# Twenty warm-up products instead of six ahead of a fused graph network kernel

## The diff under test

One number in the list of TensorE's steps: the warm-up issues 20 products of zeros instead of 6. They still wait only for the zeros, which VectorE writes first.

```diff
 PE_ORDER = """
-warm:6 zT:0/0 zT:1/1 o1:0/2 o1:1/3 m:0/4 s2:0/5 ...
+warm:20 zT:0/0 zT:1/1 o1:0/2 o1:1/3 m:0/4 s2:0/5 ...
```

More of the change, by code:

```diff
@@ L40 @@
 PE_ORDER = """
-warm:6 zT:0/0 zT:1/1 o1:0/2 o1:1/3 m:0/4 s2:0/5 zT:2/6 o2:0/7 s2:1/0 o1:2/1 o2:1/2 zT:3/3 s3:0/5 s2:2/6 o1:3/0 x1:0/7
+warm:20 zT:0/0 zT:1/1 o1:0/2 o1:1/3 m:0/4 s2:0/5 zT:2/6 o2:0/7 s2:1/0 o1:2/1 o2:1/2 zT:3/3 s3:0/5 s2:2/6 o1:3/0 x1:0/7
 m:1 o2:2/1 s3:1/3 s2:3/2 x1:1/5 s3:2/0 h2T:0/6 o2:3/7 x1:2/1 t:0/3 s3:3/4 h2T:1/5 agg:0/2 x1:3/0 agg:1/6 v:0/7 v:1/1
```

## The program it belongs to

```python
h = jnp.maximum(_layernorm(x, axis=-1), 0.0)
x = x + _L0_gnn_ref(h, adj, W1, b1, W2, b2, W3, b3)   # _gcn_layer: adj @ (h @ W) + b, three times, relu between
h = jnp.maximum(_layernorm(x, axis=-1), 0.0)
x = x + _L1_gnn_ref(h, adj, nodemask, Wqk, Wv)
# _L1_gnn_ref:
q, k = jnp.split(X @ Wqk, 2, axis=-1)
v = X @ Wv
agg = jnp.einsum('bij,bjd->bid', adj, k * mask[:, :, None])
w = inv_scale * mask * jnp.einsum('bid,bid->bi', q, agg)
return jax.nn.softmax(w, axis=1)[:, :, None] * v
```

## Baseline

| | before |
|---|---|
| time, median of 3 runs | 63.63 us (63.46 to 64.03) |
| profiled execution: its own time | 63.4 us |
| profiled execution: span of the slowest core (core 3) | 61.6 us |
| spans of cores 0 to 7 | 60.3, 60.2, 58.8, 61.6, 59.5, 59.8, 59.3, 59.5 us |
| TensorE busy on core 3 | 53.5 us (87%) |
| VectorE, ScalarE, GpSimd busy | 42.5, 32.9, 27.6 us |
| share of TensorE in the chain that ended last | 77% |

### Its profile

One profiled execution on the slowest core, in us unless ns is written; L12 is line 12 of the kernel. 1 busy time (PEld: TensorE's weight loads), 2 busy tenths in 40 slices (PEclk: granted clock), 3 DMA queues, 4 the chain that ended last, 5 costly groups with the idle time before them and its releaser, 6 DMA issues.

```text
span 61.6 us, 1110 instructions; the slowest of 8 cores (58.8 to 61.6 us)
## 1 busy us (share of the span) xinstructions
PE 53.5 (87%) x388; PEld 49.5 (80%) x388; DVE 42.5 (69%) x122; ACT 32.9 (53%) x70; POOL 27.6 (45%) x33
## 2 busy tenths in 40 slices
PE   2950199999879999999999999999999999999920
PEld 0300199999659999999989997999999999999910
DVE  1059303594999972377497799898999897945950
ACT  5300863306437269752756259898699767462100
POOL 4004570619910944997947999376003100025000
PEclk9999999999999999999999999999999999999999
DMA  0796999982000000000000000000000000000484
GB/s 0 225 269 145 252 245 287 295 305 106 4 0 0 11 0 0 0 0 0 5 0 0 0 0 0 0 16 0 0 0 0 0 0 0 11 0 0 188 342 151
DMA packets 3029, 4.40 MB, mean 71 GB/s; under 512 B 464, under 2 KB 1360, under 8 KB 3024
## 3 DMA queue, kind: packets, MB, share of 16 engines
q1 hardware_dynamic: 3024, 4.33, 23.6%
HBM read 3.28 MB, written 1.05 MB: 70 GB/s over the span
## 4 chain that ended last, share of the span: by engine, by line
PE 77%; DMA 9%; DVE 6%; SPq 2%; ACT 1%; issue 1%; ACTq 0%
PE psum L522 55%; PE psum L553 9%; DMA aT<-in_adjT 9%; PE psum L591 6%; PE psum L619 3%; DVE feat_lo L428 3%; DVE feat_hi L424 2%; PE psum L542 1%; ACT feat L320 1%; SPq L212 1%; PE psum L663 1%; DVE x_pair L486 1%; SPq L221 1%; PE psum L657 0%; ACTq L318 0%
## 5 line engine op out<-in xcount | busy, mean ns | idle before, releaser
L304 ACT ACTIVATE h<-x_pair,shift,rstd 128x256 f32<-128x256 f32 x16 | 8.8, 598 | 8.6 <-DVE shift L411 8.6
L270 POOL TENSOR_TENSOR rstd<-ve,minus_half 128x2 f32<-128x2 f32 x8 | 6.4, 802 | 14.0 <-DVE ve L406 13.9
L553 PEld LDWEIGHTS psum<-aT,h 128*128 128x128 f32 x32 | 5.4, 261 | 4.7 <-DMA aT<-in_adjT 4.4
L553 PE MATMUL psum<-aT,h 128*128 128x128 f32 x32 | 6.0, 355 | 3.6 <-DMA aT<-in_adjT 3.5
L522 PE MATMUL psum<-w_hi,feat_hi 128*128 128x256 f32 x32 | 8.3, 292 | 0.2 <-DVE feat_hi L424 0.2
L522 PE MATMUL psum<-w_lo,feat_hi 128*128 128x256 f32 x32 | 8.0, 282 | 0.0
L396 DVE BATCH_NORM_STATS2 stats<-x_pair 128x6 f32<-128x256 f32 x16 | 6.0, 416 | 2.7 <-DMA x_pair<-in_x 2.6
L286 POOL TENSOR_TENSOR feat_lo<-feat,feat_hi 128x512 fp32r<-128x512 f32 x4 | 5.2, 1290 | 3.5 <-DVE feat_hi L432 3.5
L522 PEld LDWEIGHTS psum<-w_hi,feat_hi 128*128 128x128 f32 x32 | 6.1, 191 | 0.6 <-issue 0.6
L522 PEld LDWEIGHTS psum<-w_lo,feat_hi 128*128 128x128 f32 x32 | 6.1, 191 | 0.0
L277 POOL TENSOR_TENSOR x_pair<-x_pair,b_all 128x512 f32<-128x512 f32 x4 | 5.7, 1425 | 0.0
(11 more groups left out here) (75 smaller groups left out, 147.4 us busy)
## 6 DMA issues: line engine op xcount, KB each, us to landing
x_pair<-in_x SPq DMA_DIRECT2D x4, 256.0 KB, 4.7
w_raw<-in_w SPq DMA_DIRECT2D x3, 256.0 KB, 5.6
out<-x_pair SPq DMA_DIRECT2D x3, 256.0 KB, 2.0
aT<-in_adjT SPq DMA_DIRECT2D x4, 128.0 KB, 6.1
qk<-in_qkT SPq DMA_DIRECT2D x2, 256.0 KB, 7.2
wv_raw<-in_wv SPq DMA_DIRECT2D x1, 256.0 KB, 7.7
out<-x_pair SPq DMA_DIRECT2D x2, 128.0 KB, 1.9
b_all<-in_b SPq DMA_DIRECT2D x1, 128.0 KB, 7.8
```

What stands on the lines that cost most here:

```text
L270: pool.tensor_tensor(rstd[p][:], ve[p][:], minus_half[:], ALU.pow).then_inc(rstd_made[layer], 1)
L304: nc.scalar.activation(dst[p][:, g], x_pair[p][:, g], ACT.Relu, bias=shift[p][:, g:g + 1], scale=rstd[p][:, g:g + 1]).then_inc(made, 1)
L553: last = nc.tensor.matmul(by_chunk("zT", p)[:, c, g], chunk(h[p][:, g], c), aT[p][:, g], start=True, stop=True)
```

## Timing with the edit

New time over old: 0.963, so faster.

| | before | after |
|---|---|---|
| time, median | 63.55 us (62.95 to 64.03, 4 runs) | 60.94 us (60.71 to 61.42, 4 runs) |
| ratio to before | | 0.963, 95% interval 0.953 to 0.973 |
| spans of cores 0 to 7 | 60.3, 60.2, 58.8, 61.6, 59.5, 59.8, 59.3, 59.5 us | 58.8, 57.7, 58.0, 58.3, 58.3, 58.6, 58.5, 58.8 us |
| first data product, slowest core (3 before, 0 after) | 7.45 us | 8.04 us |

The kernel is 2.6 us faster. The ratios in this document go by the undisturbed runs alone, so they can differ by up to half a per cent from the quotient of the medians. In the profiled executions all cores got shorter, by 0.7 us (core 7) to 3.3 us (core 3), and they now lie within 1.1 us of each other, where they spread over 2.8 us.

What follows compares the result with a forecast made beforehand. The prediction took TensorE to bound the kernel in the opening stretch, with time gained just after the first adjacency load reaching the end. Sum: 63.6 - 3.1 + 0.7 + 0.7 = 61.9 us, range 60.7 to 63.4.

Steps and rivals of the forecast that it cites:

- TensorE reaches its fast pace in time: In the warm-up, TensorE, then busy from 1.18 us, was expected to reach 2.4 GHz before or near the first data.
- The twelve 256-column products of o1 for pair 0 become 1.2 us shorter: On TensorE after the first data products, the next twelve go from 2.70 to 1.52 us, 1.2 us less.
- Up to 0.9 us, 0.7 in the sum, for warm-up products that run past the data: If the rise comes at 5 to 7 us, twenty products end up to 0.9 us past the landing at 7.4 us.
- First data products 1.9 us shorter: On TensorE, the first data products (16 records) go from 3.79 to about 1.9 us, 1.9 us less.
- 0.7 us lost because the other engines must keep up: VectorE, ScalarE and later loads must keep up with an earlier TensorE; another 0.7 us was allowed for this.
- The way to a slower kernel: Twenty slow products occupy TensorE until 9.6 us, 2.2 us past the data: 65.8 us; slower by over 1% had chance 0.06.

## Afterwards

### Why the prediction was right, and where its sum was off

The forecast was 61.9 us in a range of 60.7 to 63.4 us; measured were 60.94 us (60.71 to 61.42), 2.6 us less than before, where 1.7 us had been forecast. The measured time lies near the lower end of the range, and two terms of the sum were wrong with opposite signs.

**The main cause.** TensorE computes its first data at the fast pace instead of the slow one. Before, six warm-up products ended 3.5 us ahead of the data, and the first data products ran slowly: sixteen records in 3.79 us, then 256-column products 0.21 us apart, the pace of 1.2 GHz, until about 13 us on the slowest core. After, the sixteen take 2.22 us and the others run 0.12 us apart, all but from the first. That the place of the warm-up work counts was shown by the six products alone: held back so that they end about when the data come, with nothing added, they took the kernel from 63.7 to 62.1 us, and with no warm-up product at all it took 63.6 us, the same as with the six of before. The rest of the gain needed more work: the six held back had not reached the fast pace when they ended, on any core, while with fourteen every core reached it before the data, and the kernel took 61.0 us. The Trainium skill's page "TensorE: Matmul & The Clock Gate" says in "Part 1: The HAM clock gate" that "the default state is throttled, and activity releases the throttle". By that rule the trace agrees: on the slowest core of before the 256-column products stand 0.21 us apart at 11 us and 0.12 us apart from 13.6 us on, 6.1 us after the first data product.

**TensorE reaches its fast pace in time: right.** It was expected at 5 to 7 us. Estimated from how long the twenty products took, the rise came at about 4.0 us on the earliest core and 6.3 us on the slowest.

**The twelve 256-column products of o1 for pair 0 become 1.2 us shorter: right.** They took 1.51 us instead of 2.70.

**Up to 0.9 us, 0.7 in the sum, for warm-up products that run past the data: right.** The first data product began 0.6 us later on the slowest core (8.04 instead of 7.45 us). With 28 products instead of twenty this cost is seen alone: o1 begins 1.8 us later and the kernel takes 1.6 us longer. With 14 instead of twenty the overrun is avoided and nothing measurable is gained (60.99 us): TensorE then waits for h or the adjacency on every core.

**First data products 1.9 us shorter: too large by 0.5 us.** From the first of them to the first o1 product the slowest core went from 3.43 to 2.07 us, 1.4 us less. About 0.3 us of the 0.5 was never to be had: the forecast took 1.9 us from 3.79 us, the length of the sixteen records to the end of the last, but o1 starts 0.36 us before that end. From start to start the fast pace makes 1.83 us of 3.43 us, 1.6 us less, as the two cores of the changed kernel without a wait show. The other 0.2 us is a wait for h of pair 1 on core 0 (0.92 us on core 3), which the slow products of before did not have.

**0.7 us lost because the other engines must keep up: the step that failed.** A loss of that kind exists, but it is only the 0.2 us just named. With the opposite sign, and not foreseen, stands a gain of 0.8 us further on. On the slowest core of before the slow o1 products held up ScalarE's feat of pair 0, so that VectorE's two steps on it ran beside GpSimd's addition of b3 and took 1.38 and 1.66 us instead of 0.42 and 0.69, and TensorE waited for both. With the earlier feat the steps are finished before the addition begins. Together that is 0.6 us gained instead of 0.7 us lost, 1.3 us in all; the 0.3 us that the slow records could not give back stand against it, and the forecast came out 1.0 us too high. With those additions cut to one column of each graph for two of the four pairs, the stretch from m (the qk product) to zT of pair 2 took 2.30 us on all cores, with six products and with twenty, where the slowest cores had taken 3.63 and 2.85 us. The kernel with six products took 62.3 instead of 63.6 us and the one with twenty 60.5 instead of 60.9 us, so the extra products gained 1.8 us instead of 2.6, a difference that agrees in size but is within the noise. The page "GPSIMD Engine Reference" of the Trainium skill states under "Specifications" that GpSimd shares its SBUF interfaces with VectorE, and that VectorE instructions contend there in a 2-port mode or with two inputs in SBUF. The trace agrees for the step with two inputs: the subtraction takes 1.66 us beside the addition and 0.69 us without it. The cast has one input and goes from 0.42 to 1.38 us; in which mode it runs, no run here shows.

**The way to a slower kernel did not come about.** It was that all twenty products stay slow and hold up the data. No core was still slow after its last warm-up product, so the 65.8 us of that case were never near.

### What to carry to other kernels

Warm-up products count only if the engine's work goes on until its pace has risen, with no long pause before that (six products and then 3.5 us of idle time were worth nothing here); read it from the distance between equal products, on every core, as each core rises at another time and the slowest one sets the result. They need not meet the data exactly (a pause of 2 us behind the rise was harmless here), but the time by which they run past the data comes back at the end. When an engine's first stretch gets faster, look also at which steps of the others now run beside each other: of the 2.8 us by which the slowest core's span shrank, 0.8 us was a collision that no longer took place.

### What the runs showed of the hardware that was not expected

The granted clock of the profile reads 1.00 in a stretch where products are twice as far apart as later (0.21 and 0.12 us for 256 columns), so that column does not show this change of pace. Beside GpSimd's addition a VectorE step of 128x2 elements took 1.25 instead of 0.15 us, a cast of 128x512 1.38 instead of 0.42 us and a subtraction of 128x512 1.66 instead of 0.69 us: each loses 1.0 to 1.1 us, whatever its size. A pause of half a microsecond did no harm behind the rise, and a late rise followed where it came before it. On one core fourteen products (6.05 us of work) reached the fast pace only while the last of them ran, and behind a pause of 0.50 us the data products were fast. On another, six held-back products (2.72 us) were slow to the last, and behind a pause of 0.52 us the fast pace came only 7.6 us after the first product. How much of this the pause itself costs was not tried.
